# Rank one-hots laid out with a group's eight edges innermost, read in steps of eight

**Profiler page.** The page is one execution under the profiler, slowest core; times in us unless marked ns, Lnnn a source line. Parts: engine busy times, 40 slices in busy tenths (PEclk is TensorE's granted clock), DMA queues, the critical chain, the costliest instruction groups (busy, mean ns, idle before and its releaser), DMA issues.

```text
span 17294.5 us, 484347 instructions
## 1 busy us (share of the span) xinstructions
PE 11326.0 (65%) x137166; PEld 9030.7 (52%) x137167; DVE 12557.5 (73%) x42970; ACT 9081.5 (53%) x30201; POOL 9166.5 (53%) x9997
## 2 busy tenths in 40 slices
PE   4976666766674552555555476777777676777775
PEld 3666666666664551333333476555555575555554
DVE  6777777777773113888888788777777787777777
ACT  0077777777773332555555234555555334555554
POOL 0077777777777776555555001555555002555554
PEclk9978887778876665555555698555555797555555
DMA  1000000000005993555555587444444586444444
GB/s 60 0 3 2 2 2 2 2 2 2 2 2 194 360 367 97 187 185 186 186 187 169 152 280 240 144 144 142 144 143 133 192 278 213 143 142 144 145 144 126
DMA packets 1087008, 2269.86 MB, mean 131 GB/s; under 512 B 281027, under 2 KB 683843, under 8 KB 961092
## 3 DMA queue, kind: packets, MB, share of 16 engines
q1 hardware_dynamic: 811716, 1842.86, 31.3%
q0 software_dynamic: 273536, 407.45, 9.5%
HBM read 1445.60 MB, written 804.09 MB: 130 GB/s over the span
## 4 chain that ended last, share of the span: by engine, by line
issue 24%; POOL 20%; PE 11%; DVE 3%; ACT 1%; DMA 1%; DVEq 0%; POOLq 0%; SPq 0%; ACTq 0%
POOL arena L718 13%; PE bank L1775 8%; POOL arena L708 7%; PE bank L1851 1%; PE bank L1817 1%; PE bank L1807 1%; DVE arena L1263 1%; DVE arena L1451 1%; ACT arena L811 1%; PE bank L1891 0%; DVEq L1454 0%; DVE arena L1392 0%; PE bank L1886 0%; DMA arena<-emb_rows 0%; POOLq L707 0%
## 5 line engine op out<-in xcount | busy, mean ns | idle before, releaser
L682 POOL DMA_INDIRECT sorted_records<-arena x3232 | 3483.9, 1078 | 1861.5 <-DVE arena L1153 997.3
L718 POOL DMA_INDIRECT arena<-tail_rows,idx_c x2904 | 2867.9, 988 | 2958.7 <-DVE idx_c L1295 2307.4
L1851 PE MATMUL bank<-arena 128*128 128x65 bf16 x34560 | 2383.6, 242 | 2086.7 <-POOL arena L708 1964.1
L1851 PEld LDWEIGHTS bank<-arena 128*128 128x128 bf16 x34560 | 1973.2, 129 | 3047.4 <-issue 1650.2
L708 POOL TENSOR_TENSOR arena<-arena 128x260 bf16<-128x260 f32 x2880 | 1806.3, 627 | 2864.9 <-DVE arena L1451 2823.1
L855 ACT ACTIVATE arena<-arena,expo 128x65 f32<-128x65 f32 x11520 | 3036.8, 335 | 11.7
L1392 DVE CUSTOM_DVE_ANT_0 arena<-bank,arena 128x512 bf16<-128x512 f32 x2880 | 1983.3, 689 | 1110.2 <-PE bank L1817 759.8
L772 ACT ACTIVATE arena<-arena 128x98 bf16<-128x98 bf16 x9696 | 2774.5, 374 | 0.0
L1775 PE MATMUL bank<-arena 128*128 x34560 | 1950.7, 224 | 969.6 <-issue 711.3
L1775 PEld LDWEIGHTS bank<-arena 128*128 128x128 bf16 x34560 | 1869.7, 109 | 1050.9 <-issue 1023.5
L1817 PE MATMUL bank<-lg_rows,pick 24*128 24x512 bf16 x2880 | 1713.2, 595 | 589.8 <-issue 578.5
(11 more groups left out here) (271 smaller groups left out, 18407.0 us busy)
## 6 DMA issues: line engine op xcount, KB each, us to landing
tail_rows<-arena SPq DMA_DIRECT2D x360, 1056.0 KB
arena<-tail_one_hots SPq DMA_DIRECT2D x240, 1024.0 KB, 4.9
arena<-head_one_hots SPq DMA_DIRECT2D x240, 1024.0 KB, 6.9
arena<-edge_one_hots SPq DMA_DIRECT2D x960, 256.0 KB, 3.0
arena<-tail_lo_rows SPq DMA_DIRECT2D x120, 1024.0 KB
tail_one_hots<-arena SPq DMA_DIRECT2D x120, 1024.0 KB
arena<-head_lo_rows SPq DMA_DIRECT2D x120, 1024.0 KB
head_one_hots<-arena SPq DMA_DIRECT2D x120, 1024.0 KB, 9.4
```

Source lines behind the costliest of these rows:

```text
L682: g.indirect_dma_start(out=rec_d, out_offset=bass.IndirectOffsetOnAxis(ap=dest8[k][:, s:s + 1], axis=0), in_=rec8[k][:, 4 * s:4 * s + 4], ...
L718: g.indirect_dma_start(out=gin[u * CH + n], out_offset=None, in_=rows_d, in_offset=bass.IndirectOffsetOnAxis(ap=idx_c[u % 2][:, n:n + 1], ...
L1851: ins = t.matmul(banks[5 + n % 2][:, 0:W0], edge_oh[n // 2][:, (n % 2 * R + r) * P:(n % 2 * R + r + 1) * P], cut, start=r == 0 and k == 0, ...
```

**Timings so far.**

| what | value |
|---|---|
| time, median of 3 | 17259.41 us |
| profiled execution, its own time | 17296.21 us |
| its span in the trace | 17294.5 us |
| busy in the whole span | VectorE 73%, TensorE 65%, GpSimd 53%, ScalarE 53% |
| 2500 to 4000 us, inside the ranking | VectorE busy 1166.88, GpSimd 1168.13, ScalarE 1094.14, TensorE 1058.89 us |
| TensorE clock granted there | 0.79 of full speed |
| histogram | ends before 840 us of the span |
| ranking | about 840 to 5300 us of the span |

**Task.**

```python
def reference(x, src, dst, edge_type_50, edge_weight, beta, eps, rel_emb, fc_w, fc_b):
    edge_index = jnp.stack([src, dst])
    h = jnp.maximum(_layernorm(x), 0.0)
    # layer 0: weights by head, softmax over a head's edges, weighted sum of tails
    #   sq = segment_sum(w * w, head); ea = w / max(sqrt(sq), tiny)[head]; ...
    x = x + _L0_gnn_ref(h, edge_weight, beta, eps, edge_index)
    h = jnp.maximum(_layernorm(x), 0.0)
    # layer 1, two hops: logit = (concat(e[head], e[tail]) @ fc_w.T + fc_b) . rel[type],
    #   leaky relu, softmax over a head's edges, weighted sum of e[tail], plus e, normalised
    x = x + _L1_gnn_ref(h, rel_emb, fc_w, fc_b, edge_index, edge_type_50)
    return x
```

**Modification.** In the ranking, the one-hots of the lo and hi parts were laid out edge by edge: 128 (or 98) values of edge 0, then those of edge 1, and so on. Now they are laid out value by value, with the eight edges next to each other, by the function that the histogram already uses. Its inputs are a table in which every value is repeated eight times, and the eight head parts with stride 1, repeated for each value. The readers take one edge with a step of eight elements (16 bytes): ScalarE in L772, VectorE in L1129, TensorE in the transposes of L1690 and in both operands of L1717.

```diff
-            def one_hot(out, which, first_col, width):
-                return v.tensor_tensor(out.rearrange("p (s c) -> p s c", s=GROUP),
-                                       iota_bf[:, 0:width].unsqueeze(1).to_broadcast([P, GROUP, width]),
-                                       which[:, bass.ds(first_col, GROUP)].unsqueeze(2).to_broadcast([P, GROUP, width]),
-                                       ALU.is_equal)
...
-                one_hot(oh_lo[b], i_bf, grp * GROUP, P)
+                by_value(oh_lo[b], i_bf, grp * GROUP, P)
                 yield
-                one_hot(oh_hi[b], j_bf, grp * GROUP, NT).then_inc(oh_ready, 1)
+                by_value(oh_hi[b], j_bf, grp * GROUP, NT).then_inc(oh_ready, 1)
...
                         ins = v.tensor_tensor_reduce(
                             out=junk2[s],
                             in0=banks[4 + h][:, (s % 4) * NT:(s % 4 + 1) * NT],
-                            in1=oh_hi[b][:, s * NT:(s + 1) * NT], scale=1.0, scalar=0.0,
+                            in1=oh_hi[b].rearrange("p (c s) -> p s c", s=GROUP)[:, s, :], scale=1.0, scalar=0.0,
...
                         ins = a.activation(oh_w[b][:, (3 * c + n) * NT:(3 * c + n + 1) * NT],
-                                           oh_lo[b][:, c * P:c * P + NT], ACT.Copy,
+                                           oh_lo[b].rearrange("p (c s) -> p s c", s=GROUP)[:, c, 0:NT], ACT.Copy,
...
                     ins = t.transpose(banks[6 + b][:].bitcast(BF16)[:, s * P:(s + 1) * P],
-                                      oh_lo[b][:, s * P:(s + 1) * P], identity_bf[:])
+                                      oh_lo[b].rearrange("p (c s) -> p s c", s=GROUP)[:, s, :], identity_bf[:])
...
-                            ins = t.matmul(nxt, oh_lo[b][:, s * P:(s + 1) * P], oh_hi[b][:, s * NT:(s + 1) * NT],
+                            ins = t.matmul(nxt, oh_lo[b].rearrange("p (c s) -> p s c", s=GROUP)[:, s, :],
+                                           oh_hi[b].rearrange("p (c s) -> p s c", s=GROUP)[:, s, :],
                                            start=False, stop=False, skip_group_check=True)
```

**Forecast.** GpSimd's scatters were taken to bound the ranking, with the ring of TensorE and VectorE close behind. About 10.75 us a group instead of 11.03 gave 0.28 x 404 = 115 us less, 17145 us, range 17030 to 17290.

**After the run.** Run time stayed within half a per cent, up by 0.3%.

The changed kernel takes 17309.87 us (median of 8 runs, 17305.37 to 17313.61) against 17260.12 us for the kernel before in the same comparison: ratio 1.003, 95% interval 1.0019 to 1.0041. It is 50 us slower, where 115 us less were forecast. The two profiled executions differ by less, 17306.4 against 17294.5 us of span, because the one of the kernel before took 17296.21 us, 36 us more than its median. So the traces show what has changed inside a group, but only a part of the 50 us.

The account below looks back on a forecast made before the run.

Parts of the forecast that it names:

- shorter comparisons on VectorE: In the ranking, the two one-hot comparisons of a group would fall from 2.2 to about 1.2 us.
- a ring of TensorE and VectorE: In the ranking, squares release VectorE's next hl one-hot; 10.34 us from one to the next, little room below 11.03.
- TensorE's stepped reads: In the ranking, about 0.9 us more a group for updates, perhaps 0.5 for transposes; a quarter to a half in the ring.
- the sum: For a ranking group: scatters could go at about 10.6 us, the ring leaves little room below 11.03, about 10.75 expected.
- the excess: Scatter time over 0.98 us in the ranking, read as waiting for VectorE's two-input operations: 0.095 us a scatter, 0.76 a group.
- the square of each comparison's length: Rule for scatter waits in the ranking: excess goes with each operation's length squared, so 0.76 us a group becomes about 0.3.
- the forecast's 190: Gain in us over 404 ranking groups if GpSimd could go at about 10.6 us a group.
- The strongest rival of the forecast: All 1.4 us of TensorE's extra work enters the ranking's ring: about 17420 us; slower by over 0.2% had chance 0.18.
- each pair of updates: TensorE's histogram matmuls with both operands in steps, 0.19 us against 0.076 for a dense transpose: about 0.23 us more a pair.
- the eight transposes: TensorE's transposes of a ranking group, reading in steps: perhaps 0.5 us more a group.
- a quarter to half of 1.4 us: In the ranking, the share of the transposes, or of all TensorE's extra work, said to lie in the ring.
- Its way to the other side: All 1.4 us falls into the ranking's ring: about 11.5 us a group instead of 11.03, kernel about 17420 us.

**Why the prediction was wrong.**

The forecast was 17145 us, from 10.75 us a group instead of 11.03: the scatters would gain from shorter comparisons on VectorE, and a ring of TensorE and VectorE, lengthened by TensorE's stepped reads, would take back a part. The changed kernel took 17309.87 us, 165 us more. Of these, 98 us are ScalarE's, which the sum left out, and 67 us remain when ScalarE is given its dense reads back (17211.9 us).

**What was right: the scatters set the pace before, and VectorE's comparisons lengthened them.** In the kernel before, no gap between two of the 3,232 scatters exceeds 0.35 us, and giving VectorE two more buffers brought nothing (17298.19 us against 17267.8). The 688 scatters that began at least 0.1 us before the end of a two-input comparison took 1.441 us on average, all others 0.980. Nearly all the excess is in the 688, and the time left in the comparison gives the excess with a correlation of 0.97. The timelines before and after (start, duration) show one of each:

```profile
3051.17 1.21 DVE L1090 TENSOR_TENSOR arena<-iota_bf,arena 128x1024 bf16<-128x1024 bf16 x1
3051.62 1.63 POOL L682 DMA_INDIRECT sorted_records<-arena  x1 [0.30 <-issue]
```

```profile
3051.42 0.68 DVE L1012 TENSOR_TENSOR arena<-arena 128x1024 bf16<-128x1024 bf16 x1
3051.72 1.24 POOL L682 DMA_INDIRECT sorted_records<-arena  x1 [0.30 <-issue]
```

The two comparisons of a group, for the lo and the hi one-hot, fell from 1.21 to 0.68 and from 0.96 to 0.56 us, and the excess of a group from 0.78 us to 0.19, where the forecast had 0.76 to 0.3. That is 0.6 us a group, 240 us in 404 groups. The Trainium skill, "SBUF — State Buffer", section "SBUF: two separate sides", says that VectorE's operations with two on-chip inputs and GpSimd's reads exclude each other over a shared pair of ports: whichever starts first has the pair for its whole instruction, and the other is blocked. The trace agrees for the scatters that began during a comparison. It does not show the other direction: lo comparisons that began during a scatter took 1.22 us, like the others.

**The size came out in part by luck.** The forecast let the excess go with the square of each comparison's length, as if scatters began at any time. Worked out from the starts in the traces (what each scatter took beyond 0.977 us, by the comparison in which it began), the kernel before lost 199 us behind the lo comparison, none behind the hi one, and 124 us behind the hl one, which the change leaves as it is. The changed kernel lost 25, 32 and 24 us. So about 100 of the 240 us came from scatters that met an unchanged comparison less often or later, and not from a shorter one. With ScalarE's reads dense and four buffers for the hl one-hot, where the scatters run without gaps again, the excess was 0.30 us a group, just the forecast's number, but 90 of its 130 us lay behind the hi comparison. Against the kernel before with the same four buffers that made 185 us (17113.09 against 17298.19), close to the forecast's 190.

**What failed: the sum had no term for ScalarE.** It priced TensorE's stepped reads and left out the 24 scalings a group, which read the lo one-hot in steps as well. From the start of one scaling to the next they took 0.269 us dense and 0.364 us in steps of 16 bytes, 0.095 us more for 98 elements: 24 x 0.095 = 2.3 us a group. ScalarE had about 2.7 us of idle time a group (370.8 us in 136 groups), most of it behind TensorE and so not free for it. After, it was busy 92% of the stage. In three groups of every four it did not pause, and they took 10.24 to 10.31 us each; the fourth, with the turn of the loop, took 13.57; together 11.09 us a group against 11.03 in the traced execution of the kernel before. What the scatters had gained, 240 us, went into 253 us of gaps between them.

**This is the main cause of the slower time, and it was shown from four sides.** With ScalarE's reads dense and all else of the change kept, the kernel took 17211.9 us instead of 17309.87, faster than before. (ScalarE then scales other elements than wanted, as many and in the same time as in the kernel before, 372 ns each.) With ScalarE's reads in steps and nothing else changed, the kernel before took 17314.7 us instead of 17260.8. With the one-hot that ScalarE does not read in the new layout, and the other as before, it took 17202.72 us. And once VectorE's hl one-hot had four buffers, the stepped reads of ScalarE alone made 200 us: 17313.03 against 17113.09. TensorE's clock is no rival: the changed kernel ran its ranking at a granted clock of 0.80 of full speed and, with four buffers, at 0.73, in the same time.

A page of the Trainium skill bears on it: "SBUF — State Buffer", section "Door 1: The DMA port swizzle", says that "each access that crosses to a new line pays a penalty", the lines being 16 bytes. A step of eight bf16 elements is 16 bytes, so each element lies in a new line. The trace agrees for ScalarE (0.269 to 0.364 us) and for VectorE's answers (0.179 to 0.243 us from one to the next). The same note gives eight bf16 elements as how far one can step for free; at just that step the traces show the cost, and the measurement decides. No run here shows where the limit lies, since no smaller step was tried.

**The strongest rival of the forecast was a ring of two engines, and it was real.** In it TensorE's sums of squares free the buffer of VectorE's next hl one-hot, VectorE then takes its answers, and TensorE waits for those before its next questions and squares. The forecast read 10.34 us a group for it and let TensorE's stepped reads lengthen it. It put 0.23 us on each pair of updates; the mean pair took 0.53 us instead of 0.28, so 0.25, as forecast. It put perhaps 0.5 us on the eight transposes; they took 0.66 instead of 0.62. It left out that VectorE's answers would take 0.065 us more each, 0.5 us for the eight of a group. In sum the steps added about 1.5 us a group on the two engines where the forecast had 1.4, but not where it had them. The ring held indeed: with ScalarE dense it kept the group at 10.88 us, against the 10.75 forecast, and cutting it with two more buffers gave 10.55 and 99 us. The forecast's own terms allowed this: 10.34 plus a quarter to half of 1.4 us is 10.7 to 11.0. (Its way to the other side doesn't add up: 10.34 and all of the 1.4 us are 11.7 us and not 11.5.)

The ring's 10.34 us also missed the turn of the loop, once in four groups; what the turn adds was not tested by itself. VectorE stands still there twice, as the timeline after shows:

```profile
3040.27 0.42 DVE L1092 COPY arena<-arena 128x32 f32 x1 [3.23 <-issue]
...
3042.49 0.17 DVE L1138 TENSOR_SCALAR arena<-arena 128x8 int32<-128x8 int32 x1 [1.67 <-issue]
```

The kernel before had the same two pauses (2.96 and 1.56 us in one turn), hidden behind the scatters. So even without ScalarE's cost the change gives 49 us and not the forecast 115.

**What to carry to other kernels.**

When a layout is changed for the engine that writes a buffer, price every reader of it by its own count of instructions, the idle engine's too: 0.1 us on each of 24 small reads was worth more than a whole comparison saved. An engine with a quarter of its time idle has room only where that idle time doesn't stand behind another engine; read which wait ends it before counting on it. And a gain that the slowest engine could take (here 0.6 us a group) arrives only as far as the next ring allows; measure that ring over a whole turn of the loop, its seam included, not from one group to the next. Where one engine's instruction holds another's, look in the trace at which instructions meet before shortening one: here the hi comparison, one of the two shortened, had held no scatter.

**What the runs showed of the hardware that was not expected.**

- ScalarE's copy with scale of 98 bf16 elements from on-chip memory slows from 0.269 to 0.364 us, from one start to the next, when it reads with a step of 16 bytes; the layout of the buffer and the other engines' reads of it don't matter (1232.4 us for 3244 scalings in the kernel before with that step alone, 1235.4 for 3245 in the changed one).
- A transpose on TensorE that reads its source in the same steps hardly slows (eight in 0.66 us against 0.62), while a pair of matmuls with both operands in steps does (0.53 us on average against 0.28). It is nearly all due to one operand: with the hi one-hot alone in steps the pair took 0.52 us.
- In the kernel before, an indirect scatter was held by a VectorE comparison only where it began during it, or in five cases less than 0.1 us ahead of it; one that began earlier ran its 0.98 us. The comparison that began during a scatter was not lengthened (lo comparisons 1.22 us, the same as outside).
